# Narrow position logits, a late last finish and reordered attention chunks in an attention and mixture-of-experts layer

### Which function is being tuned?

```python
x = x + attn(layernorm(x))
x = x + ffn(layernorm(x))

def attn(x):                      # per head
    content = q @ k.T / 8
    offsets = clip(j - i, -128, 128) + 128
    rp = q @ Wr.T + br            # 257 relative positions
    pos = take_along_axis(rp, offsets)
    return softmax(content + pos) @ v

def ffn(x):
    shared = sum(gelu(x @ up_s) @ down_s)            # 2 experts
    gate = top 4 of softmax(x @ router_w.T)
    routed = sum(gelu(x @ up_r) * gate @ down_r)     # 16 experts
    return shared + routed
```

### What was edited?

Three parts. The matmul for the position logits makes only the 257 distinct columns in place of 512, and VectorE fills the 128 columns on the left and the 127 on the right with broadcast copies, followed by a drain. The band's six chunks go from steps 26 to 31 to steps 18, 20, 23, 25, 28 and 30, the position logits of group 1 move to step 22 of group 0, and the first patch moves ahead of them; the first V product of a group is issued one step later (both first products at step 3), and OA's copy waits for the last product into OA alone. The last group's finish moves from the start of the expert stage to behind the gate products of expert 2.

```diff
+BAND = (18, 20, 23, 25, 28, 30)
+
 def kc_at(c):
-    return (4 * (c // NKC % 4) + 5 + c % NKC) % NKC
+    q4, i = 4 * (c // NKC % 4), c % NKC
+    if i in BAND:
+        return (q4 - 1 + BAND.index(i)) % NKC
+    return (q4 + 5 + i - sum(b < i for b in BAND)) % NKC
 
 def rp_step(g):
-    return 2 if g == 0 else (g - 1) * NKC + 12
+    return 2 if g == 0 else 22 if g == 1 else (g - 1) * NKC + 12
@@ def tensor_rp
-        mm(E, PP[n % 2][:, :],
+        mm(E, PP[n % 2][:, 0:257],
            qaug[g % 2][r // 4][0:68, VB * 512 + j * 128:VB * 512 + (j + 1) * 128],
-           wraug[0:68, :], True, True).then_inc(t_rp, 1)
+           wraug[0:68, 128:385], True, True).then_inc(t_rp, 1)
@@ def tensor_pv
+        if c % (4 * NKC) == 0:
+            p = c // (4 * NKC)
+            E.wait_ge(d_v[p % 2], 32 * (p // 2 + 1) + (32 if p % 2 == 0 else 0))
         for hh in range(2):
             if i == 0 and g:
                 E.wait_ge(v_oa if hh == 0 else v_ob, g)
             r = mm(...)
+            if hh == 0 and i == NKC - 1:
+                r.then_inc(t_oa, 1)
         r.then_inc(t_pv, 1)
@@ def tensor_program
-            if i == 26:
+            if i == BAND[0]:
                 E.wait_ge(d_pos[g % 2], 16 * (g // 2 + 1))
...
-            if c >= 2:
-                if (c - 2) % (4 * NKC) == 0:
-                    p = (c - 2) // (4 * NKC)
-                    E.wait_ge(d_v[p % 2], 32 * (p // 2 + 1) + (32 if p % 2 == 0 else 0))
+
+            if c >= 2 and not (g and i == 2):
+                if g and i == 3:
+                    tensor_pv(E, c - 3)
                 tensor_pv(E, c - 2)
@@ def vector_rp
-            E.tensor_copy(rpsb[:, r * 512:(r + 1) * 512], PP[n % 2][:, :]).then_inc(v_rp, 1)
+            E.tensor_copy(rpsb[:, r * 512 + 128:r * 512 + 385], PP[n % 2][:, 0:257])
+            E.tensor_copy(rpsb[:, r * 512:r * 512 + 128],
+                          PP[n % 2][:, 0:1].to_broadcast([128, 128]))
+            E.tensor_copy(rpsb[:, r * 512 + 385:(r + 1) * 512],
+                          PP[n % 2][:, 256:257].to_broadcast([128, 127]))
+            E.drain().then_inc(v_rp, 1)
@@ def vector_out
+        E.wait_ge(t_oa, g + 1)
+        E.tensor_copy(osb[0], OA[:, :]).then_inc(v_oa, 1)
         E.wait_ge(t_pv, NKC * (g + 1))
-        E.tensor_copy(osb[0], OA[:, :]).then_inc(v_oa, 1)
         E.tensor_copy(osb[1], OB[:, :]).then_inc(v_ob, 1)
@@ def vector_program
         for g in range(NG - 2):
-            vector_rp(E, g + 1)
             if g == 0:
                 vector_patch(E, 0)
+            vector_rp(E, g + 1)
             vector_patch(E, g + 1)
             vector_out(E, g)
             vector_finish(E, g)
...
                 for k in range(7):
                     vector_route(E, 0, k)
-                vector_finish(E, NG - 1)
...
                 if th == 0 and e == NE - 1:
                     vector_gateT(E, 1)
+                if th == 0 and e == 2:
+                    vector_finish(E, NG - 1)
```

More of the change, by code:

```diff
@@ L202, in build_program @@
     d_rpw, t_rp, v_rp, v_patch = sems("d_rpw t_rp v_rp v_patch")
-    t_qk, s_exp, t_pv, v_oa, v_ob, v_epf = sems("t_qk s_exp t_pv v_oa v_ob v_epf")
+    t_qk, s_exp, t_pv, t_oa, v_oa, v_ob, v_epf = sems("t_qk s_exp t_pv t_oa v_oa v_ob v_epf")
     d_wrt, d_gst, d_out = sems("d_wrt d_gst d_out")
```

### Where does the old version spend its time?

One profiled execution on the slowest core, in us unless ns is written; L12 is line 12 of the kernel. 1 busy time (PEld: TensorE's weight loads), 2 busy tenths in 40 slices (PEclk: granted clock), 3 DMA queues, 4 the chain that ended last, 5 costly groups with the idle time before them and its releaser, 6 DMA issues.

```text
span 2578.1 us, 36136 instructions; the slowest of 8 cores (2573.1 to 2578.1 us)
## 1 busy us (share of the span) xinstructions
PE 2435.1 (94%) x11631; PEld 1062.3 (41%) x11860; DVE 1414.1 (55%) x1899; ACT 1360.5 (53%) x1603; POOL 135.7 (5%) x142
## 2 busy tenths in 40 slices
PE   2999997999999999999999988999999999999999
PEld 0333442444444444444444433444444444444444
DVE  3555572455555444444445577566666545655656
ACT  2433432899999998999999971231311112111111
POOL 3000011000000000000000000000000000000000
PEclk8999997999999999999999999999999999999999
DMA  9332326634342434242423232644444467456454
GB/s 186 106 99 90 101 84 180 164 71 99 75 99 67 107 75 107 75 107 71 103 75 85 69 62 30 106 74 83 89 87 74 66 139 109 76 85 98 76 85 103
DMA packets 188343, 240.86 MB, mean 93 GB/s; under 512 B 9634, under 2 KB 142050, under 8 KB 186116
## 3 DMA queue, kind: packets, MB, share of 16 engines
q0 software_dynamic: 64784, 98.80, 23.4%
q1 hardware_dynamic: 123380, 139.74, 19.5%
HBM read 257.02 MB, written 63.50 MB: 124 GB/s over the span
## 4 chain that ended last, share of the span: by engine, by line
PE 85%; DVE 4%; DMA 4%; DVEq 3%; issue 2%; ACT 2%; SPq 0%; ACTq 0%; POOLq 0%
PE SP L421 50%; PE OB L421 14%; PE OA L421 12%; PE PP L421 9%; DMA big<-e_hbm 1%; DVE edgt L790 1%; DVEq L792 1%; ACT bfc L1131 1%; DMA f32s<-wdnT 1%; DVE big L900 1%; DMA big<-rp_hbm 1%; DMA rp_hbm<-f32s 0%; ACT f32c L1089 0%; DMA f32c<-brpad 0%; DVEq L837 0%
## 5 line engine op out<-in xcount | busy, mean ns | idle before, releaser
L1131 ACT ACTIVATE bfc<-SP 128x1024 bf16<-128x1024 f32 x1024 | 1006.1, 1023 | 94.9 <-PE SP L421 67.2
L421 PE MATMUL SP<-big 66*128 66x512 bf16 (+4 forms) x3000 | 786.2, 354 | 18.1 <-DVE x_own L909 7.6
L421 PE MATMUL SP<-big,f32s 128*128 128x512 bf16 x2822 | 634.9, 379 | 18.2 <-DVE x_own L909 5.4
L1089 ACT ACTIVATE f32c<-SP 128x512 f32<-128x512 f32 x256 | 152.5, 597 | 672.5 <-PE SP L421 653.7
L421 PEld LDWEIGHTS SP<-big,f32s 128*128 128x128 bf16 x2880 | 280.7, 98 | 357.6 <-issue 22.3
L421 PEld LDWEIGHTS SP<-big 66*128 66x128 bf16 (+1 forms) x3008 | 252.3, 97 | 415.9 <-issue 272.0
L421 PE MATMUL OB<-bfc,f32s 128*128 128x512 bf16 x1023 | 389.6, 381 | 12.8 <-DVE edgt L791 6.9
L421 PE MATMUL OA<-bfc,f32s 128*128 128x512 bf16 x921 | 352.2, 382 | 24.3 <-DVE edgt L790 15.8
L900 DVE TENSOR_TENSOR big<-f32c,bfc 128x512 bf16<-128x512 f32 x256 | 176.2, 692 | 263.2 <-ACT f32c L1089 249.9
L704 DVE CAST f32s<-PP 128x512 bf16<-128x512 f32 x256 | 177.0, 692 | 138.5 <-PE PP L421 135.9
L909 DVE TENSOR_TENSOR x_own<-x_own,SP 128x512 f32<-128x512 f32 x288 | 194.2, 686 | 72.2 <-PE SP L421 70.5
(11 more groups left out here) (143 smaller groups left out, 1683.9 us busy)
## 6 DMA issues: line engine op xcount, KB each, us to landing
f32s<-wupT POOLq DMA_DIRECT2D x36, 1024.0 KB, 14.9
rp_hbm<-f32s SPq DMA_DIRECT2D x32, 1024.0 KB, 5.2
big<-rp_hbm SPq DMA_DIRECT2D x32, 768.0 KB, 5.4
big<-wdnT POOLq DMA_DIRECT2D x18, 1024.0 KB, 10.0
f32s<-wdnT POOLq DMA_DIRECT2D x18, 1024.0 KB, 10.4
big<-q_hbm SPq DMA_DIRECT2D x64, 256.0 KB, 6.0
x_own<-xT SPq DMA_DIRECT2D x4, 2048.0 KB, 11.9
big<-xT SPq DMA_DIRECT2D x4, 2048.0 KB, 12.2
```

The lines of the kernel that those rows point to most:

```text
L421: return E.matmul(dst, lhsT, rhs, start=start, stop=stop, skip_group_check=True)
L1089: E.activation(dst, UP[u % 2], AF.Gelu).then_inc(s_u, 1)
L1131: E.activation(pch[c % 4], SP[c % 2][:, :], AF.Exp).then_inc(s_exp, 1)
```

### How long did it take before?

| | value |
|---|---|
| median of three runs | 2581.55 us (2581.52 to 2610.02) |
| the profiled execution | 2579.65 us, span 2578.1 us |
| spans of the 8 cores | 2573.1 to 2578.1 us |
| mean granted PE clock | 0.985 to 0.987 |
| PE busy | 2435.1 us (94%) |
| VectorE (DVE) busy | 1414.1 us (55%) |
| ScalarE (ACT) busy | 1360.5 us (53%) |
| chain that ended last | PE 85%, DVE 4%, DMA 4% |
| its largest parts | PE to SP 50%, to OB 14%, to OA 12%, to PP 9% |
| DMA rp_hbm<-f32s, issue to landing | 5.2 us (median of 32) |
| DMA big<-rp_hbm, issue to landing | 5.4 us (median of 32) |

### What happened to the run time?

The edit saved 1.2% of the run time.

The changed kernel takes 2554.46 us in the median of four runs, three of which lie at 2551.11 to 2557.15 us. The ratio to the kernel before is 0.9875, with a 95% interval of 0.9829 to 0.9921 (this ratio and the later ones leave runs out in which the cores of a die were slowed down as a whole, here one of 2821.97 us; the medians do not). So the change gives 27 us between the medians and 32 us (1.25%) by the ratio. That is faster beyond the noise, but by less than 2%, and only about half of the 55 us forecast.

The account below looks back on a forecast made before the run. The prediction took ScalarE to set the pace of the attention stage. A gain of 53 us in the groups, plus 7 for the late finish, less 6 in group 0, made 54 us: 2526 us, range 2500 to 2556.

Parts of the forecast that it names:

- the band: Band steps standing alone in each group: they borrow from short neighbours through the two logit buffers, some 0.8 us a group.
- The hand-over: Between groups: the early OA copy and the later first V product should hide one gap of 0.84 us.
- The narrow product: Eight position-logits steps a group: 257 columns in place of 512 shorten each by about 0.1 us, to 0.98.
- The loss to VectorE: Position-logits copies: three plus a drain, 1.1 us against a step of 0.98; the lag reaches PE, 0.7 us a group lost.
- The late finish: Last group's finish: moving it removes most of PE's 7.6 us wait for the residual adds, 7 us gained.
- The start: Group 0: the band comes at step 18 while its positions still need a store and a load, 6 us lost.
- The 34.4 us for a group: Attention stage: the time a group of 32 steps was taken to last before the change.
- The 31.4 us for the exps alone: Attention stage: the time the exps alone were taken to need in a group of 32 steps.
- 53 us for 31 groups: Attention groups: up to 2.4 us a group given back, 0.7 us of it lost, leaving 1.7 x 31.

### Why the forecast promised too much

**The main cause of the shortfall is the band.** The forecast said that band steps standing alone borrow from their short neighbours through the two logit buffers, and booked some 0.8 us a group as gained. They cost 0.32 us a group instead: with the band put back in one piece, all else kept, a steady group took 32.09 us in place of 32.41, and the kernel 2543.33 us in place of 2554.46. Over 31 groups that step of the forecast is wrong by 35 us, from a gain of 25 to a loss of 10.

The reason lies in what sets the pace. The forecast named ScalarE, so that PE would have time left in a plain step. But the logits of chunk c need the buffer of chunk c-2, so two steps are also a ring: the exp of c-2 runs 1.02 us, PE's first logits follow 0.14 us later, and the exp of c starts 0.75 us after them. That is 1.91 us, exactly two plain steps of 0.956 us, while PE's own work in a step is 0.87 us, and ScalarE starts an exp 0.92 us after the last where the logits are ready early. The ring has no slack, whatever the engines have, and every matmul added to the logits of a lone step comes on top: leaving out the 24 position matmuls of a group took 1.31 us off it, 0.055 us each, all the time they take. Idle time of a short step can't be kept for a long one. In a row of long steps PE passes from one to the next without waiting for a buffer, so that each costs PE's work in the step, about 0.09 us less than standing alone.

**The hand-over was mis-sized.** All 0.84 us of its gap was booked as hidden. With the first V product and OA's copy put back as they were, groups grew from 32.41 to 32.92 us, so the two gave 0.51 us. The direction was right, but the postponed V products pile up in the group's fourth step, where four of them stand before the next logits, and a gap of 0.28 us stays.

**The narrow product was right in size.** Its eight steps were forecast to gain 0.1 us each; with the wide product and the single copy put back groups took 33.26 us, 0.85 us more.

**The loss to VectorE did not come.** The forecast took 0.7 us a group off for the lag of its three copies, at an estimated 1.1 us a product against a step of 0.98 us. The lag exists, but the copies cost 1.01 us a product, so it grows by 0.03 us in place of 0.12. After eight products it is about 0.2 us, which the two buffers hold, and PE's products came 0.98 us apart without a wait. This error of 22 us had the opposite sign and hid more than half of the error on the band.

**The ends were right in the mean.** The late finish was forecast to give 7 us: with the finish alone put back, the stretch from the last exp to the end took 1047.4 us in place of 1038.1, so it gave 9 us. The start was forecast to lose 6 us: group 0 grew from 57.6 to 62.6 us in the mean of the cores, and groups 0 and 1 together from 91.3 to 96.3 us. What was not seen is that the loss is uneven. In one core the two groups took 104.4 us, and in five of the six kernels of the experiments a core with such a slow start was the slowest and so set the kernel's time.

**The starting figures were rough.** The 34.4 us for a group was the exps' busy and idle time divided by 32, slow first group included; a steady group took 33.42 us. The 31.4 us for the exps alone was their busy time, but their records overlap: even plain steps, 32 of 0.956 us, make 30.6 us.

In sum, the forecast had 53 us for 31 groups. Less 35 for the band and 10 for the hand-over, and with 22 for VectorE, that makes 30; the trace shows 26.5 us over the last 30 groups, since the first and the fourth group of each pair of heads gained less than the others. That the measured 2554.46 us still lies inside the forecast's range of 2500 to 2556 us is owed to two errors of opposite sign, and not to the mechanism.

### What carries over to other kernels?

Where two engines hand buffers back and forth, compare two numbers with the pace: the work of each engine in a step, and the time of the whole ring from one use of a buffer to its next, divided by the number of buffers. If the ring is as long as the step, no step has slack even if both engines have idle time; spreading heavy steps out makes each of them pay in full, and they are better kept together or moved off the ring. Before charging one engine's lag to another, take what the lag grows by in an item, multiply it by the items in a row, and compare that with the time that the buffers between them hold.

### What did the runs show of the hardware?

A wait of 1.5 us was followed by a loss of several times its length. In core 7 of the changed kernel PE waited that long at step 12 of group 1 for the q rows; the windows view of that core shows the granted clock (the last but two of the columns, behind the busy times of the five engines):

```profile
501.00:514.00 13.00, 11.46 (x37) 4.72 (x37) 5.34 (x19) 6.86 (x7) 0.00 (x0) 0.61 0.04 11
```

A mean of 0.61 is little above half, and five exps in a row start 1.92 us apart here in place of 0.96: PE ran most of this stretch at 1.2 GHz. The group took 39.1 us in place of 32.4. In the ten microseconds before and after it the same view shows 1.00. The Trainium skill, page "TensorE: Matmul & The Clock Gate", section "What's actually happening", has these two levels, half rate as the default and full rate once activity releases it; the trace agrees with both levels. What the runs add is the price: where the ring between the two engines has no slack, 1.5 us of waiting became nearly 7 us, and the later groups, as long as those of the other cores, did not win it back.

Not every such wait has this price. With the band put back in one piece PE waited 2.2 us at the same place in core 3, the granted clock stayed at 1.00, and the group took 34.4 us, only 2.3 us more than a steady one. What decides between the two was not tested.
